# Squared lengths of the first eight batches as columns spread by TensorE, and the language product between the grams

### What does this kernel compute?

```python
x_norm = xn / jnp.maximum(jnp.linalg.norm(xn, axis=-1, keepdims=True), 1e-12)   # xn: (512 nodes, 64, 128)
mean_sim = jnp.einsum('nbl,mbl->nm', x_norm, x_norm) / B                        # 512 x 512, summed over batches
_, idx = jax.lax.top_k(mean_sim, k + 1)                                         # the neighbours of each node
...                                                                             # masked, scaled: An
out = jnp.einsum('sd,sbl->dbl', An, xw) + bias
x = _layernorm(x + out)
```

### What was edited?

The first eight batches (`EARLY = 2` quads) leave the rows and DRAM. `FirstColumns.add` has the squares as the stationary operand and a column of ones as the moving one, so that each batch's sums come out as four columns of 128. `spread` transposes each column, broadcast along the free axis, into the bank `odd`, which gives the row on all partitions, and `unit` multiplies from that bank. The other 14 quads keep the way through DRAM, in six phases on two banks. The language product goes to one bank (`ops.degrees`) in four pieces between grams 3 and 8, its split on ScalarE and VectorE likewise. The token weights are made on VectorE before batch 24.

```diff
+class FirstColumns:
+
+
+    def __init__(self, k, sums_bank, rows_bank, sums):
+        self.k, self.bank, self.rows, self.sums = k, sums_bank, rows_bank, sums
+        self.d, self.root, self.rn = (
+            t.bitcast(F32)[:, at:at + 4 * EARLY * C].rearrange("p (b c) -> p b c", c=C)
+            for t, at in ((k.wa_h[:], 0), (k.wa_h[:], 4 * EARLY * C), (k.wa_l[:], 0)))
+        self.clamped, self.root_r, self.exp_r, self.sq_r, self.half_r, self.ready, self.rows_r = (k.sem(n) for n in (
+            "first_clamped", "first_root", "first_exp", "first_squared", "first_half", "first_ready", "first_rows"))
+
+    def of(self, t, q):
+        return t[:, 4 * q:4 * q + 4, :].rearrange("p j c -> p (j c)")
+
+    def add(self, pe, q, squares):
+        need(pe, self.clamped, q)
+        for j in range(4):
+            for c in range(C):
+                at = (4 * q + j) * C + c
+                last = self.k.nc.tensor.matmul(self.bank[:, at:at + 1], squares[j][:, c * P:(c + 1) * P], self.k.ones[:, 0:1],
+                                               start=True, stop=True, skip_group_check=True)
+            last.then_inc(self.sums, 1)
+
+    def clamp(self, dve, q):
+        dve.wait_ge(self.sums, 4 * (q + 1))
+        self.k.nc.vector.tensor_scalar(self.of(self.d, q), self.bank[:, 4 * q * C:4 * (q + 1) * C], 1.0, 1e-24, ALU.mult,
+                                       ALU.max).then_inc(self.clamped, 1)
+
+    def take_root(self, act, q):
+        nc, d, root, rn = self.k.nc, self.of(self.d, q), self.of(self.root, q), self.of(self.rn, q)
+        act.wait_ge(self.clamped, q + 1)
+        nc.scalar.activation(root, d, ACT.Ln).then_inc(self.root_r, 1)
+        act.wait_ge(self.root_r, q + 1)
+        nc.scalar.activation(rn, root, ACT.Exp, scale=-0.5).then_inc(self.exp_r, 1)
+        act.wait_ge(self.exp_r, q + 1)
+        nc.scalar.activation(root, rn, ACT.Square).then_inc(self.sq_r, 1)
+
+    def refine(self, dve, q):
+        nc, d, root, rn = self.k.nc, self.of(self.d, q), self.of(self.root, q), self.of(self.rn, q)
+        dve.wait_ge(self.sq_r, q + 1)
+        nc.vector.scalar_tensor_tensor(root, d, -0.5 * S_RN, root, ALU.mult, ALU.mult).then_inc(self.half_r, 1)
+        dve.wait_ge(self.half_r, q + 1)
+        nc.vector.scalar_tensor_tensor(rn, root, 1.5 * S_RN, rn, ALU.add, ALU.mult).then_inc(self.ready, 1)
+
+    def spread(self, pe, b, sim):
+        pe.wait_ge(self.ready, b // 4 + 1)
+        need(pe, sim.unit_ready, b)
+        for c in range(C):
+            last = self.k.nc.tensor.transpose(self.rows[:, c * P:(c + 1) * P], self.rn[:, b, c:c + 1].broadcast_to([P, P]),
+                                              self.k.ident[:])
+        last.then_inc(self.rows_r, 1)
+
+    def unit(self, dve, b, sim):
+        r = b % sim.R
+        dve.wait_ge(self.rows_r, b + 1)
+        need(dve, sim.hi_ready, b - sim.R + 1)
+        need(dve, sim.lo_ready, b - sim.R + 1)
+        self.k.nc.vector.tensor_tensor(sim.unit[:, r, :], self.k.X[:, b, :], self.rows[:], ALU.mult).then_inc(sim.unit_ready, 1)
+
...
-    def spread_row(self, queue, b, stored, landed):
+    def spread_row(self, queue, n, b, stored, landed):
         queue.wait_ge(stored, 16)
-        need(queue, self.unit_ready, b - self.ring + 1)
-        queue.dma_start(self.rnb[b % self.ring], self.k.rn_rows[b].partition_broadcast(P)).then_inc(landed[b % self.ring], 16)
-
-    def unit_of(self, dve, b, landed, nth):
+        if n >= self.ring:
+            queue.wait_ge(self.unit_ready, b - self.ring + 1)
+        queue.dma_start(self.rnb[n % self.ring], self.k.rn_rows[b].partition_broadcast(P)).then_inc(landed[n % self.ring], 16)
...
-PHASES = (1, 2, 2, 3, 3, 2, 3)
+EARLY = 2
+PHASES = (1, 2, 2, 3, 3, 3)
+BANK_OF = (0, 0, 1, 0, 1, 0)
...
-    SHARED = (0, 2)
-    ROW_SUMS_BEFORE = {2: 4, 5: 5, 7: 6, 11: 7, 14: 8, 18: 9, 22: 10, 25: 11, 29: 12, 33: 13, 36: 14, 39: 15}
-    SQUARES_BEFORE = {1: 4, 2: 4, 3: 5, 4: 5, 5: 6, 6: 6, 9: 7, 10: 7, 12: 8, 13: 8, 16: 9, 17: 9, 20: 10, 21: 10, 23: 11, 24: 11,
-                      27: 12, 28: 12, 31: 13, 32: 13, 34: 14, 35: 14, 37: 15, 38: 15}
-    CLAMP_BEFORE = {5: 2, 15: 3, 26: 4, 33: 5, 43: 6}
-    REFINE_BEFORE = {7: 2, 17: 3, 28: 4, 35: 5, 45: 6}
-    STORE_BEFORE = {4: 1, 9: 2, 18: 3, 30: 4}
+    SHARED = (0,)
+    ROW_SUMS_BEFORE = {3: 2, 5: 3, 7: 4, 9: 5, 11: 6, 12: 7, 14: 8, 16: 9, 19: 10, 22: 11, 25: 12, 28: 13, 31: 14, 34: 15}
+    SQUARES_BEFORE = {3: (2, 2), 4: (3,), 5: (3,), 6: (4,), 7: (4,), 8: (5,), 9: (5, 6), 10: (6, 7), 11: (7,), 12: (8,), 13: (8,),
+                      14: (9,), 15: (9,), 17: (10,), 18: (10,), 20: (11,), 21: (11,), 23: (12,), 24: (12,), 26: (13,),
+                      27: (13,), 29: (14,), 30: (14,), 32: (15,), 33: (15,)}
+    CLAMP_BEFORE = {5: 0, 8: 1, 13: 2, 18: 3, 27: 4, 36: 5}
+    REFINE_BEFORE = {6: 0, 9: 1, 15: 2, 20: 3, 29: 4, 38: 5}
+    STORE_BEFORE = {8: 0, 10: 1, 16: 2, 21: 3, 30: 4}
     BY_POOL = 36
-    LAG = 2
+    FIRST = 4 * EARLY
...
-        mix.during_load(pair[1:4], ops.degrees[:, 0:1])
+        spare = ops.degrees
+        mix.during_load([spare] * 3, spare[:, N - 1:N])
+        mix.lang.regions = [spare[:], spare[:, 0:N - P], spare[:, 0:N - 2 * P], spare[:, N - P:N]]
...
+            if cleared_by.get(q):
+                pe.wait_ge(cleared_by[q].clamped, 1)
+            if phase is phases[2] and q == phase.quads[0]:
+                pe.wait_ge(sim.unit_ready, FIRST)
...
-                phases[0].store(pool)
-                for b in range(BY_POOL):
+                for b in range(FIRST, BY_POOL):
                     if b in STORE_BEFORE:
                         phases[STORE_BEFORE[b]].store(pool)
-                    sim.spread_row(pool, b, phase_of[b // 4].stored[b // 4], sim.rn_in)
-                phases[-2].store(pool)
...
                 squares_on_act(act, 0, range(2))
-                phases[0].take_root(act)
+                first.take_root(act, 0)
                 squares_on_act(act, 1, range(4))
-                act.wait_ge(mix.win["wl"], 16)
-                mix.lang.square_source(act, mix.a[:], lo[:].bitcast(BF16))
-                squares_on_act(act, 2, range(2))
-                mix.lang.hi_of(act, (0,), 1)
-                phases[1].take_root(act)
-                squares_on_act(act, 3, range(4))
-                mix.lang.hi_of(act, (1, 3), 3)
-                mix.lang.hi_of(act, (2,), 4)
                 made = {q: 0 for q in range(CHUNKS)}
                 for b in range(B):
-                    if b in SQUARES_BEFORE:
-                        q = SQUARES_BEFORE[b]
+                    if b == 1:
+                        first.take_root(act, 1)
+                    if b == 2:
+                        act.wait_ge(mix.win["wl"], 16)
+                        mix.lang.square_source(act, mix.a[:], ops.sim[:].rearrange("p c n -> p (c n)")[:, 0:2 * N].bitcast(BF16)
+                                               .rearrange("p (c n) -> p c n", c=C))
+                    for q in SQUARES_BEFORE.get(b, ()):
                         squares_on_act(act, q, range(made[q], made[q] + 2))
                         made[q] += 2
+                    if b == 5:
+                        mix.lang.hi_of(act, (0,), 1)
+                    if b == 8:
+                        mix.lang.hi_of(act, (1, 3), 3)
+                    if b == 10:
+                        mix.lang.hi_of(act, (2,), 4)
                     if b in CLAMP_BEFORE:
                         phases[CLAMP_BEFORE[b]].take_root(act)
                     sim.take_hi(act, b - b % R, b % R, b < R)
...
-                row_sums(pe, 0)
-                pe.wait_ge(mix.win["wl"], 16)
-                mix.lang.multiply(0, chunks(mix.a), chunks(mix.a))
-                mix.lang.sum_source(pe)
-                row_sums(pe, 1)
-                row_sums(pe, 2)
-                for d in (1, 3, 2):
-                    mix.lang.multiply(d, chunks(mix.a), chunks(mix.a))
-                row_sums(pe, 3)
+                pe.wait_ge(sq_act, 2)
+                pe.wait_ge(sq_dve, 2)
+                first.add(pe, 0, squares[0])
+                first.spread(pe, 0, sim)
+                first.spread(pe, 1, sim)
+                pe.wait_ge(sq_act, 6)
+                first.add(pe, 1, squares[1])
                 for b in range(B):
+                    if b + 2 < FIRST:
+                        first.spread(pe, b + 2, sim)
+                    if b == 3:
+                        pe.wait_ge(first.clamped, EARLY)
+                        mix.lang.sum_source(pe)
                     if b in ROW_SUMS_BEFORE:
                         row_sums(pe, ROW_SUMS_BEFORE[b])
-                    if b == 0:
-                        pe.wait_ge(mix.lang.lo_r, 2 * C - 1)
+                    if b == 4:
+                        pe.wait_ge(mix.lang.chain, 1)
+                        mix.lang.multiply(0, chunks(mix.a), chunks(mix.a))
+                    if b == 6:
+                        pe.wait_ge(mix.lang.lo_r, 2)
```

(122 more changed lines are left out.)

### Where does the old version spend its time?

How to read it: one execution, slowest core, us unless ns; L and a number is a source line. 1 busy time by engine, 2 the same in 40 slices (tenths; PEclk the granted TensorE clock), 3 DMA queues, 4 the chain that set the end, 5 groups by cost and what they waited for, 6 DMA issues and landing times. The chain is left out here.

```text
span 1361.1 us, 28443 instructions
## 1 busy us (share of the span) xinstructions
PE 1290.7 (95%) x8826; PEld 720.3 (53%) x8826; DVE 1060.6 (78%) x2167; ACT 818.4 (60%) x1366; POOL 500.8 (37%) x840
## 2 busy tenths in 40 slices
PE   5789879999999999999999999999988988999998
PEld 2445545555555455555555555555544556455554
DVE  4678788888888868888888888888789877356665
ACT  6565636777777744555555555555535546577776
POOL 2222147788788701222222222222211010344443
PEclk9899989999999999999999999999989997999999
DMA  9957100100000012222222222222134520222222
GB/s 334 343 163 241 49 0 1 33 0 0 0 0 0 0 32 39 40 40 40 40 42 42 39 39 39 39 43 42 32 127 147 162 73 1 78 86 82 80 77 93
DMA packets 120232, 93.80 MB, mean 69 GB/s; under 512 B 88032, under 2 KB 88160, under 8 KB 120160
## 3 DMA queue, kind: packets, MB, share of 16 engines
q1 hardware_dynamic: 115888, 80.17, 21.0%
q0 software_dynamic: 4272, 12.72, 2.8%
HBM read 54.86 MB, written 17.04 MB: 53 GB/s over the span
## 5 line engine op out<-in xcount | busy, mean ns | idle before, releaser
L2431 POOL TENSOR_TENSOR sq_lo<-sq,sq_hi 128x512 f16<-128x512 f32 x56 | 64.8, 1157 | 130.9 <-ACT sq_hi L2080 130.9
L535 PE MATMUL work<-unit_lo,unit_hi 128*128 128x512 f16 x256 | 92.5, 392 | 15.7 <-DVE unit_lo L513 15.6
L1311 PE MATMUL work<-an_h,xwh 128*128 128x512 f16 x256 | 97.5, 381 | 2.1 <-DVE an_l L1194 2.0
L535 PE MATMUL work<-tg_l,tg_h 128*128 128x512 f16 x256 | 91.5, 393 | 8.3 <-DVE gs L2248 3.5
L1313 PE MATMUL work<-an_h,xwl 128*128 128x512 f16 x256 | 97.6, 381 | 0.0
L1312 PE MATMUL work<-an_l,xwh 128*128 128x512 f16 x256 | 97.5, 381 | 0.0
L2062 PE MATMUL work<-m_h,xT 128*128 128x512 f16 x256 | 97.0, 379 | 0.0
L2063 PE MATMUL work<-m_l,xT 128*128 128x512 f16 x256 | 97.0, 379 | 0.0
L2064 PE MATMUL work<-m_h,xT 128*128 128x512 f16 x256 | 97.0, 379 | 0.0
L1265 POOL TENSOR_TENSOR x_all<-x_all,t 128x512 f32 (+1 forms) x64 | 81.3, 1271 | 11.8 <-ACT t L1147 6.5
L1133 ACT ACTIVATE yh<-x_all,rstd 128x512 f16 (+1 forms) x64 | 46.2, 722 | 53.4 <-POOL rstd L1284 50.6
(11 more groups left out here) (532 smaller groups left out, 4474.2 us busy)
## 6 DMA issues: line engine op xcount, KB each, us to landing
x_all<-in_x_dram SPq DMA_DIRECT2D x16, 1024.0 KB, 17.6
xT<-rn_rows SPq DMA_DIRECT2D x64, 256.0 KB, 3.6
out_dram<-x_all SPq DMA_DIRECT2D x64, 256.0 KB, 2.0
tl<-rn_rows POOLq DMA_DIRECT2D x29, 256.0 KB, 5.7
tl<-rn_rows SPq DMA_DIRECT2D x23, 256.0 KB, 4.4
fifth_row<-rn_rows POOLq DMA_DIRECT2D x7, 256.0 KB, 5.1
fifth_row<-rn_rows SPq DMA_DIRECT2D x5, 256.0 KB, 5.6
weights_a<-in_L_gnn_W_lang_dram SPq DMA_DIRECT2D x1, 1024.0 KB, 9.5
```

Source lines behind the costliest of these rows:

```text
L535: nc.tensor.matmul(pair[i][:], stat, lo[:, r, :], start=first, stop=False, skip_group_check=True)
L1311: nc.tensor.matmul(po[r][:], wh[:, r, cs], an_h[:, c, :], start=(c == 0), stop=False)
L2431: pool.tensor_tensor(sq_lo[:, j, :], sq[:], sq_hi[:, j, :], ALU.subtract).then_inc(sq_l, 1)
```

### How long did it take before?

| | |
|---|---|
| median of 3 executions | 1361.49 us (1355.51 to 1366.06) |
| profiled execution | 1362.79 us, span 1361.1 us |
| busy share of the span | PE 95%, DVE 78%, ACT 60%, POOL 37% |
| mean granted TensorE clock | 0.979 of full speed |
| DMA from 6 to 60 us | 387 GB/s or more from 20 us on |
| language product on TensorE, 32 matmul records | 11.2 us busy |
| its squares on ScalarE, one instruction | 1.89 us |
| four f32 transpositions of 128 x 128 (a later place) | 0.66 us from the start of the first to the end of the last |
| one `unit` multiplication on VectorE | 686 ns |
| one high half on ScalarE, one low half on VectorE | 625 ns, 685 ns |

### What was expected?

It took the squared lengths' way through DRAM as the first bound, TensorE as the later one; 3.5 - 3.5 + 7 = 7 us won, so 1361.5 - 7 = 1354.5 us, range 1345 to 1362.

### What happened to the run time?

The kernel now needs 3.1% more time.

The changed kernel takes 1402.94 us (1399.15 to 1404.22) against 1361.62 us before, a ratio of 1.031 (95% interval 1.0285 to 1.0336): 41 us slower. The profiled execution is 1404.22 us with a span of 1402.5 us. The forecast was 1354.5 us.

A forecast was written before the change was run, and what follows sets the result against it.

The forecast's parts named there:

- 3.5 us of added TensorE work: Behind the low half of batch 7: two quads' row sums and the last language piece add about 3.5 us on TensorE.
- 7 us of idle time given back: Behind the low half of batch 7: of TensorE's idle time, 5.1 and 1.4 us, plus lost clock, 7 us return.
- The first term: Up to the low half of batch 7: it comes near 49 us instead of 52.44, some 3.5 us earlier.
- The first gram starts near 21 to 22 us.: Start of the grams: first gram after the second quad's sums, 8 us earlier than the 30.12 us of before.
- up to double: One-column passes at the slow start: thirty-two take about 3.6 us later in the kernel, up to about double here.
- The low half of batch 7 comes near 49 us.: On VectorE, behind batch 8's row from DRAM, taken to be there near 48 us: some 3.5 us earlier than 52.44.
- The idle time behind that point shrinks, 7 us are given back, as the rows are asked for earlier.: TensorE behind the low half of batch 7: rows asked for earlier and DMA engines free sooner give back 7 us.
- the lost clock: TensorE behind the low half of batch 7: counted with the idle time as left to win, no size of its own.
- All stages behind stay as they are: Everything after the stage of the grams: no change in time.
- The other side: Added TensorE work and ScalarE's crowded start delay gram 8 beyond the gain: about 1365 us; no chance of its own given.

### Why was the prediction wrong?

The measured outcome, 41 us slower, comes for about two thirds from the order of the instructions, not from the new way of the lengths; the last third stays open. The change put the language product, the squares, the row sums and the clamps at fixed places between the first grams, each close to the instruction that waits for it. Every engine works off its program in order, so one late item stops TensorE, ScalarE and VectorE in turn. With only these places moved back towards the old ones, and the columns kept, the kernel took 1375.3 instead of 1402.9 us (1.011 instead of 1.031 of the kernel before): 27.6 of the 41 us. Conversely, the kernel before with only the squares and row sums of quads 3 to 7, and the clamp, refine and store of quads 3 and 4, at late places like the new ones, and no columns, took 1371.2 us (1.007).

The forecast added 3.5 us won up to the low half of batch 7, 3.5 us of added TensorE work behind it and 7 us of idle time given back. The first term came out as 6.3 us lost; behind that low half the stage took 37.8 us longer, where the forecast had it 3.5 us shorter.

- **"The first gram starts near 21 to 22 us."** It started at 26.31 us, 3.8 us earlier than before instead of 8. Up to the first quad the forecast held: its 32 one-column passes took 6.96 us, within the "up to double" of 3.6 us that it allowed, the sums ended at 14.45 us and the small chain at 15.8. The miss lies behind that. The second quad's passes took another 6.7 us, again about 0.22 us each, and so alone more than the 5 to 6 us that the forecast left for everything between the small chain and the first gram. The three groups of four transpositions took 1.1 us each instead of 0.66. The direction was right; the time from the small chain to the first gram was sized at 5 to 6 us and measured 10.5.
- **"The low half of batch 7 comes near 49 us."** It came at 58.75 us. The sum knew ScalarE's load, but added up work, not order. ScalarE stood idle 6.27 us for a language piece that TensorE began at 37.39 us, with batch 5 scaled since 36.8 us and its high half made at 43.67. Then VectorE's clamp, which stands ahead of the low half of batch 7, waited 8.5 us for the sums of quad 4; TensorE began them at 56.33 us, behind two more language pieces of 3.7 us. The first row from DRAM, which the forecast took for the limit and had there near 48 us, was only asked for at 51.0 us. With the product alone moved back ahead of the first gram, low half 7 came only 2.7 us earlier, which two profiles of the same instructions can also differ by, but low half 9 came 10.2 us earlier (64.8 instead of 75.0 us), and the kernel took 1393.7 us, a ratio of 1.021.
- **"The idle time behind that point shrinks, 7 us are given back, as the rows are asked for earlier."** This is the step that failed most. The rows were asked for later. Before, quad 4's sums were made before the third gram, at 33.0 us; now they were made before gram 7, at 56.3 us, and the clamp stood 8.5 us for them. The rows of quads 3 and 4 went to DRAM at 61.96 us instead of 44.46, those of quads 5 and 6 at 88.83 instead of 64.87. The forecast gave no row for the earlier start. The new table does have the later clamps at earlier numbers (13, 18, 27, 36 instead of 15, 26, 33, 43), but the row sums that they wait for stand at 11, 16, 25 and 34, only two grams ahead, where the old distance was four. At a distance of two, the clamp stands ahead of the low half of the very gram that TensorE wants next, so TensorE runs dry while VectorE clamps, scales and subtracts: 2.1 us before the gram of batch 11. With the last four clamps two batches later the waits for row sums fell from 28.1 to 11.1 us and the kernel took 1391.2 us (1.020).
- **The clock as amplifier.** From 60 to 100 us the mean granted clock was 0.70, before 0.96. The gram of batch 8, at the lower level, took 2.8 us (68.11 to 70.93 us) where the same eleven matmuls take 1.4 us (before, the first gram: 30.12 to 31.53 us) at the upper one. The forecast counted the lost clock as something to win, and more of it was lost: the first matmul of the gram of batch 9, behind a wait of 3.8 us, took 0.61 us instead of 0.38. The Trainium skill ("TensorE: Matmul & The Clock Gate", Part 1) says that the slow clock is the default and that activity releases it; from 60 to 100 us the trace agrees, in that the matmuls are slow behind TensorE's waits. From 17.86 to 29.90 us it does not: there TensorE worked with hardly a gap and its instructions kept the length of the lower clock.
- **The three parts overlap.** The language product back alone takes 0.010 off the ratio, the later clamps alone 0.011, both together 0.016, and earlier sums on top of them another 0.005. They don't add up, as a wait that one removes hides another. The clamps' distance alone, tried in the kernel before, cost only 0.002: its clamps waited 18.9 us instead of 4.9 for the row sums, but the rows from DRAM were waited for 6.6 us less (17.6 instead of 24.2 us over the stage).
- **"All stages behind stay as they are"** held: 1208.2 us from the last gram of this stage to the end before, 1205.5 us after.
- **The other side** was named by its mechanism (added work on TensorE and ScalarE's crowded start) and with a wait of some 10 us for the first row from DRAM, at 1365 us, above the forecast's own range. That counted the delay once, and at the wrong item: the longest wait for a row was 5.3 us, that for row sums 8.5. In the trace the new waits came at one phase after another, and the low halves fell from 6.3 us behind at batch 7 to 20.2 us at batch 9, 31.5 at batch 15 and 47.2 at batch 34.

What stays open: the kernel with the columns and all three placements moved back is still 1.011 of the kernel before, some 14 us. Part can be seen: the token weights on VectorE before batch 24 put 2.5 us between two low halves (3.71 us apart instead of 1.20), and the clamps wait 9.9 us for row sums from 40 to 200 us instead of 4.9. The waits for rows from DRAM are no larger than before (22.9 us in eight waits, before 24.2 in eight). How much of the 14 us the columns' products on TensorE cost, or the six phases in place of seven, was not measured apart. Up to batch 6 such a kernel was level with the kernel before (45.91 against 45.90 us), but two profiles of the same instructions differed there by up to 3.7 us.

### What carries over to other kernels?

When work on a chain of engines is moved by tables, compare for each item the place where it is made with the place where it is waited for, on every engine; the number of the batch before which it stands tells nothing by itself. A wait that stands ahead of the step that feeds the next gram empties the pipeline, and an earlier start of the first gram is worth nothing if the sums that feed batch 8 slip behind gram 3. Take the duration of an added instruction from a stretch with the clock that it will have.

### What did the runs show of the hardware?

TensorE worked almost without a gap for some 12 us and its instructions kept the length of the lower clock. Instructions of line L290 in the changed kernel, f32 products with a one-column moving operand (min/median/max ns, first and last start):

```profile
L290 PE MATMUL degrees<-ones,weights_b x32: 344/352/353, 7.5 to 14.1; 128*128 128x1 f32 x32
```

They took 352 ns, and one started each 0.22 us (6.96 us for 32). The same form later in the kernel before, at 183.8 us, took 250 ns, 3.64 us for 32. From 17.86 to 26.3 us TensorE was busy with hardly a gap on transpositions and on the second 32. Yet the first gram's 512-column matmul, at 26.31 us, took 0.63 us, the length that it has at the lower clock; only the second gram's, at 29.90 us, took 0.38. The granted clock that the windows view gives for this stretch is 1.00 (stretch, its us, TensorE's busy us, granted clock, DMA share, GB/s):

```profile
15.00:30.00 15.00, 13.25 (x60) 1.00 1.05 387
```

Here the durations of the instructions told the clock, the column did not.

The same instructions can also get either clock. Two kernels with the language product back ahead of the first gram differ only in the places of clamps, refines and stores from batch 13 on. From 26 to 32 us TensorE was busy throughout in both; the first line is the kernel with the product alone moved back, the second has the later clamps too:

```profile
26.00:32.00 6.00, 6.00 (x43) 0.76 1.05 387
26.00:32.00 6.00, 6.00 (x55) 1.00 1.05 388
```

The low half of batch 2 came at 36.46 us in the first and at 32.73 in the second. So a difference of 3 or 4 us between single profiles of this stretch says nothing of an edit.
